# Three of four blocks split, instead of two, in layers three and four of a graph network

## The edit

The number of split blocks of a tile in layers three and four goes from two to three (`SPLIT = 3`). The copy of ScalarE and the subtraction of VectorE cover 3 x 512 columns instead of 2 x 512; TensorE makes two plain fp32 instructions and nine split products in a tile, instead of four and six. The upper and lower halves of the source are made for three blocks of four. The buffers of the split tile, still four deep, are 48 KB per partition instead of 32 KB. They are laid over `t_hi` to `t_lo2` and over `dst_row`, which the attention layer uses and which is moved next to them.

```diff
         src_lo = sb("src_lo", [P, BLOCKS, D], F32R)
+        SPLIT = 3
+        with nc.sbuf_tensor("split_hi_t", [P, 4, SPLIT, C], F32R) as split_hi_t:
+            with nc.sbuf_tensor("split_lo_t", [P, 4, SPLIT, C], F32R) as split_lo_t:
+                pass
...
         t_lo2 = sb("t_lo2", [P, LAG, C], F32R)
+        dst_row = sb("dst_row", [P, N])
         kept = nc.dram_tensor("kept", [GROUPS * TILES * P, B * C], F32, kind="Internal").ap()
         nat_a = sb("nat_a", [P, BLOCKS, D])
         nat_b = sb("nat_b", [P, BLOCKS, D])
-        dst_row = sb("dst_row", [P, N])
...
-                    for q in (0, 1):
+                    for q in range(B - SPLIT):
                         nc.tensor.matmul(acc[:, :], nat[:, k * B + q, :], ring[:, k % SLOTS, q, :], start=opens and q == 0, stop=False)
...
-                    for q in (2, 3):
+                    for q in range(B - SPLIT, B):
                         jb = k * B + q
-                        hi, lo = split_slot(t_hi2, t_hi, k)[:, q - 2, :], split_slot(t_lo2, t_lo, k)[:, q - 2, :]
+                        hi, lo = split_hi_t[:, k % 4, q - B + SPLIT, :], split_lo_t[:, k % 4, q - B + SPLIT, :]
...
-                blk = slice(k * B + 2 * (p > L0), (k + 1) * B)
+                blk = slice(k * B + (B - SPLIT) * (p > L0), (k + 1) * B)
...
-                    nc.scalar.activation(split_slot(t_hi2, t_hi, k), ring[:, k % SLOTS, 2:B, :], ACT.Copy).then_inc(split_hi, 1)
+                    nc.scalar.activation(split_hi_t[:, k % 4, :, :], ring[:, k % SLOTS, B - SPLIT:B, :], ACT.Copy).then_inc(split_hi, 1)
...
-                    nc.vector.tensor_tensor(split_slot(t_lo2, t_lo, k), ring[:, k % SLOTS, 2:B, :],
-                                            split_slot(t_hi2, t_hi, k).bitcast(F32), ALU.subtract).then_inc(split_lo, 1)
+                    nc.vector.tensor_tensor(split_lo_t[:, k % 4, :, :], ring[:, k % SLOTS, B - SPLIT:B, :],
+                                            split_hi_t[:, k % 4, :, :].bitcast(F32), ALU.subtract).then_inc(split_lo, 1)
```

## What the kernel has to compute

```python
h = relu(layernorm(x)); x = x + gated_gnn(h)            # adj @ h, then a GRU cell
h = relu(layernorm(x)); x = x + attention(h)            # weights from adj.T, then adj.T * weights @ H
h = relu(layernorm(x)); x = x + gcn(h)                  # relu(((d*adj_hat*d) @ h) @ W), d = degree**-0.5
h = relu(layernorm(x)); x = x + hyperbolic(h)           # adj @ (gamma*XW) over adj @ (gamma-1), norms, artanh, tanh
```

## Baseline

| | before |
|---|---|
| time, median of 3 runs | 1298.16 us (1297.28 to 1299.05) |
| the profiled execution's own time | 1298.2 us |
| its span in the profile | 1296.4 us |
| PE busy, whole span | 1207.9 us (93%) |
| DVE busy, whole span | 860.3 us (66%) |
| ACT busy, whole span | 687.6 us (53%) |
| 785 to 1035 us (layer three): PE, DVE, ACT busy | 244.13, 157.39, 131.64 us of 250; 283 GB/s |
| 1035 to 1285 us (layer four): PE, DVE, ACT busy | 246.48, 111.57, 105.39 us of 250; 226 GB/s |
| granted TensorE clock in both stretches | 1.00 |

### Its profile

How to read it: one execution, slowest core, us unless ns; L and a number is a source line. 1 busy time by engine, 2 the same in 40 slices (tenths; PEclk the granted TensorE clock), 3 DMA queues, 4 the chain that set the end, 5 groups by cost and what they waited for, 6 DMA issues and landing times. The chain is left out here.

```text
span 1296.4 us, 19478 instructions
## 1 busy us (share of the span) xinstructions
PE 1207.9 (93%) x5388; PEld 693.8 (54%) x5388; DVE 860.3 (66%) x1706; ACT 687.6 (53%) x1589; POOL 399.9 (31%) x372
## 2 busy tenths in 40 slices
PE   5799999999998899999999889999999999999995
PEld 4677777777777333333333346666665544444442
DVE  6756656656656989999999945666666444444442
ACT  3576666666667546565564134555555534444442
POOL 4644435444434222333233872111123100000000
PEclk8899999999999999999999999999999999999998
DMA  9699999999999557666676558888877677766761
GB/s 336 232 317 347 345 342 348 349 339 339 344 344 348 184 171 232 204 197 194 209 226 198 191 173 294 295 294 297 296 283 273 226 256 245 236 240 236 251 236 47
DMA packets 115531, 340.74 MB, mean 263 GB/s; under 512 B 7728, under 2 KB 17200, under 8 KB 99120
## 3 DMA queue, kind: packets, MB, share of 16 engines
q1 hardware_dynamic: 108672, 337.67, 75.9%
q10 hardware_dynamic: 6832, 2.76, 0.8%
HBM read 271.19 MB, written 69.21 MB: 263 GB/s over the span
## 5 line engine op out<-in xcount | busy, mean ns | idle before, releaser
L1026 DVE TENSOR_TENSOR t_lo<-t_ps,t_hi 128x512 fp32r<-128x512 f32 x256 | 172.0, 687 | 147.0 <-ACT t_hi L715 146.7
L446 PE MATMUL acc_ps<-att_p,nat_a 128*128 128x512 f32 x512 | 241.3, 607 | 25.5 <-POOL att_p L1161 16.0
L981 DVE TENSOR_TENSOR t_lo<-ring,t_hi 128x1024 fp32r<-128x1024 f32 x128 | 161.9, 1266 | 132.3 <-ACT t_hi L652 127.0
L1136 POOL TENSOR_TENSOR t_out<-t_hi,t_lo 128x512 f32<-128x512 f32 x128 | 167.1, 1308 | 194.7 <-DVE t_lo L1026 187.5
L652 ACT ACTIVATE t_hi<-ring 128x1024 fp32r<-128x1024 f32 x128 | 135.0, 1055 | 135.8 <-DMA ring<-kept 135.8
L446 PEld LDWEIGHTS acc_ps<-att_p,nat_a 128*128 128x128 f32 x512 | 90.5, 189 | 170.0 <-issue 126.8
L715 ACT ACTIVATE t_hi<-t_ps 128x512 fp32r<-128x512 f32 x256 | 149.3, 605 | 35.8 <-PE t_ps L483 33.6
L483 PE MATMUL t_ps<-ident,ring 128*128 128x128 f32 x1024 | 156.8, 278 | 8.5 <-DMA ring<-in_adj_dram 8.5
L483 PEld LDWEIGHTS t_ps<-ident,ring 128*128 128x128 f32 x1024 | 130.6, 143 | 42.7 <-issue 9.4
L1017 DVE SCALAR_TENSOR_TENSOR att_w<-t_ps,exp_ms,ring 128x512 f32<-128x512 f32 x224 | 153.1, 740 | 0.0
L1161 POOL TENSOR_TENSOR att_p<-att_w,ring 128x512 f32<-128x512 f32 x64 | 85.4, 1334 | 206.9 <-DVE att_w L1017 196.0
(11 more groups left out here) (169 smaller groups left out, 1551.6 us busy)
## 6 DMA issues: line engine op xcount, KB each, us to landing
ring<-in_adj_dram SPq DMA_DIRECT2D x128, 1024.0 KB, 6.0
ring<-kept SPq DMA_DIRECT2D x128, 1024.0 KB, 4.8
kept<-t_out SPq DMA_DIRECT2D x128, 512.0 KB, 8.0
x_all<-in_x_dram SPq DMA_DIRECT2D x8, 256.0 KB, 9.0
out_dram<-x_new ACTq DMA_DIRECT2D x8, 256.0 KB, 5.5
w_nat<-in_L_gnn_W_ih_dram ACTq DMA_DIRECT2D x1, 192.0 KB, 5.7
w_nat<-in_L_gnn_W_hh_dram ACTq DMA_DIRECT2D x1, 192.0 KB, 6.6
w_nat<-in_L_gnn_W_msg_dram ACTq DMA_DIRECT2D x1, 64.0 KB, 2.8
```

Of the source, the lines that this page charges most:

```text
L446: nc.tensor.matmul(acc_ps[:, :], nat_a[:, jb, :], att_p[:, jb % PBUFS, :], start=jb == 0, stop=jb == BLOCKS - 1).then_inc(att_mm, 1)
L981: nc.vector.tensor_tensor(split_slot(t_lo2, t_lo, k), ring[:, k % SLOTS, 2:B, :], split_slot(t_hi2, t_hi, k).bitcast(F32), ALU.subtract).t ...
L1026: nc.vector.tensor_tensor(t_lo[:, jb % LAG, :], t_ps[jb % LAG][:, :], t_hi[:, jb % LAG, :].bitcast(F32), ALU.subtract).then_inc(lo_ready, 1)
L1136: g_.tensor_tensor(t_out[:, k % 2, jb % B, :], t_hi[:, jb % LAG, :].bitcast(F32), t_lo[:, jb % LAG, :].bitcast(F32), ALU.add).then_inc(hal ...
```

## Forecast, written ahead of the run

Layers three and four were taken as bound by TensorE, layer three nearly as much by a VectorE chain; 1298.2 - 10 + 9 - 1 + 1 = 1297 us, 8 times in 10 between 1286 and 1306 us.

## Measured

Slower: a run takes 0.63% more time than it did.

The changed kernel takes 1306.56 us, the median of 20 runs (1299.78 to 1310.20), against 1297.97 us before (1296.02 to 1302.66, 20 runs). The ratio is 1.0063, with a 95% interval from 1.0052 to 1.0074: it is slower by 0.6%. The profiled execution has a span of 1304.0 us, against 1296.4 us before.

A forecast was written before the change was run, and what follows sets the result against it.

The forecast's parts named there:

- TensorE's saving for each tile: Layers three and four, stored tile without tail work: three blocks split cost TensorE 2.93 us instead of 3.10, 0.17 us less.
- Layer four gains about 10 us: Layer four: VectorE idles 2.4 to 3.7 us before subtractions, so some 10 us are gained after small new waits.
- the 1 us for wider source halves: Source preparation: making the source halves wider costs about 1 us once.
- Layer three's later groups lose 9 us to a chain on VectorE: Layer three, seven groups with this tail: a group goes from 29.0 to about 30.3 us, 9 us lost.
- three longer subtractions: Layer three, VectorE from norms to sum: each 1.23 us subtraction grows about 0.6 us, the stretch by 1.8 us.
- some 0.3 to 0.5 us given back before them: Layer three, from sum to norms: TensorE reaches the weight product one block earlier, which can give back 0.3 to 0.5 us.
- The first group of layer three gains 1 us: Layer three's first group, which has another tail, should gain about 1 us.
- The way to the slower side that was named: Layer three: ScalarE's longer copies lie between transposed rows and norms; group 31.5 us, time about 1306 us; slower had 0.34.

## Afterwards

### Why the prediction missed

The forecast was 1297 us, gain and loss nearly cancelling, in a range from 1286 to 1306 us. The kernel takes 1306.56 us, 8.6 us more than before. The main cause is layer three, where VectorE's longer subtractions make the groups longer by more than TensorE saves: with three blocks split in layer three alone the kernel took 1313.65 us, 16.0 us more than the 1297.65 us before, and with three blocks split in layer four alone 1289.6 us, 8.0 us less.

**TensorE's saving for each tile, from two plain fp32 instructions fewer and three split products more: right.** Forecast 3.10 to 2.93 us; measured 2.94 us between tiles.

**Layer four gains about 10 us: right in kind, too large in sum.** Its seven later groups went from 35.65 to 34.29 us, 9.5 us in all, with VectorE still waiting for TensorE by 2.5 us at the end of each. Its first group, in which layer three's last tail runs, lost 2.2 us (37.69 us instead of 35.50), of which the forecast had at most the 1 us for wider source halves. With GpSimd's lower halves of the source back at two blocks this group took 36.31 us, against 37.45 us at the same granted clock of 1.00: that 1 us was right in size, though it is not all of the loss.

**Layer three's later groups lose 9 us to a chain on VectorE: the size was right, the chain incomplete.** The forecast had three longer subtractions between the norms that GpSimd hands over and the sum of the two accumulators of the group, 1.8 us, less some 0.3 to 0.5 us given back before them: 30.3 us for a group. Measured: 30.23 us for the usual one, and 9.6 us for the seven. Both agree in part by luck. The stretch from norms to sum grew by 1.4 us, not 1.8, since each subtraction grew by 0.53 us (1.23 to 1.76 us), not by the forecast's 0.6 us, and since the sum had waited a little for TensorE before. The stretch from the sum to the norms gave back only 0.1 us, because a fourth subtraction, that of tile 2, holds up GpSimd's first step of the normalisation, which took 1.62 us instead of 1.09. And of the 9.6 us, 1.6 us are one group at a lower clock, which the forecast did not have; the last of the seven lost only 0.2 us. With the subtractions of tiles 2, 3 and 4 kept at 1024 columns that step took 1.09 us and a group 29.70 us; with those of tiles 6, 7 and 0, which lie between the norms and the sum, kept short a group took 29.05 us. The Trainium skill says the same in the page "SBUF — State Buffer", section "Who interferes with whom": a VectorE instruction with two SBUF inputs contends with a GpSimd instruction that reads SBUF, and the one that comes second waits until the first is done. The trace agrees: both the subtraction and GpSimd's step end within 0.05 us of each other, at 924.43 and 924.48 us.

**The first group of layer three gains 1 us: wrong, and the step that failed.** From the start of the attention layer's last products to the first sum it took 33.82 us instead of 29.09 in the profiled executions, 4.7 us more. The forecast carried the tile's saving over to a group in which nothing is prepared ahead. There the copy and the subtraction of tile 0 start when the attention layer has ended, and the change shortens the plain work that covers them by one block, 0.86 us, and lengthens the two copies, of source and tile, and the subtraction by about 0.2, 0.4 and 0.5 us. TensorE's wait for the first lower part went from 0.56 to 2.60 us, which is these four together.

The length of the group is set later, at tile 4 (of 0 to 7). ScalarE's copy of this tile stands behind a step of the attention layer's tail that needs GpSimd's normalisation. VectorE reaches this normalisation 1.4 us later, and beside the longer subtractions its first two steps on GpSimd took 1.62 and 2.33 us instead of 1.09 and 1.80. TensorE began the split products of tile 4 at 21.03 us behind the attention layer's last products, after a wait of 2.03 us; before, it began them at about 17.8 us, without a wait. In three other kernels with the same program up to here the clock fell at tile 0, TensorE came to tile 4 some 1.5 us later and waited only 0.53 to 0.56 us, and yet it went on at 21.03 to 21.05 us and the group took 32.2 us. So 3.1 of the 4.7 us are the later tile 4.

The other 1.6 us are the granted clock behind it: from there to the sum it was 0.87 on average and took 12.79 us, against 1.00 and 11.16 us in those three. In a fourth such kernel TensorE went on at 21.90 us and the group took 33.05 us, so it varies from one execution to another. The forecast's 1 us for wider source halves is not the cause here: with GpSimd's lower halves back at two blocks the kernel took 1305.97 us, as slow as the changed one, and the two waits stayed at 2.46 and 1.71 us.

**What the forecast left out: TensorE's clock.** Behind the new waits the granted clock fell in some groups: 0.57 on average over 3.7 us after the wait at tile 4, and 0.88 over 14 us in one later group, which took 31.83 us instead of 30.23. With unread products in both waits of the later groups, so that TensorE stood for 0.38 and 0.18 us instead of 1.25 and 1.91, no later group was long (30.76 us for the first of the seven, 30.25 us at most for the others) and the kernel took 1302.71 us, 3.9 us less (3.6 us less if each is taken against the kernel before on its own chip). In the profiled executions of the three kernels that have the change's program in these groups, without such products, one, two and three of the seven were long, by 1.3 to 1.7 us each, about 3 us in the mean. This bears the 3.6 to 3.9 us out, but that they lie wholly in these groups is not shown: of the 4.1 us between the two profiled executions only 1.4 us do. The Trainium skill tells of it in the page "TensorE: Matmul & The Clock Gate", section "HAM oscillation — how this bites in real kernels": waits inside a loop, there for transfers, let TensorE's clock fall, and what follows runs slow. The runs agree as to the kind, here with waits for VectorE. They also show that not every such wait is followed by a fall: in the profiled execution one long group of seven was. The longer of the two waits seems to be the one that matters, though only single executions say so: with waits of 1.24 and 1.37 us (tiles 2, 3 and 4 kept short) none of seven groups was long, and with none ahead of the weight product and 1.90 us ahead of the transposes (tiles 6, 7 and 0 kept short) two were.

With three blocks split in layer three alone, the profiled execution was 15.8 us longer than that before. Its trace places 11.3 us in the seven later groups, 8.4 us of them the chain and 2.9 us two groups at a lower clock, 3.1 us in the first group, 1.1 us ahead of layer three, where the program is unchanged, and 0.3 us in layer four.

The way to the slower side that was named, ScalarE's copies coming to lie between the transposes and the norms with 31.5 us for a group and 1306 us in all, gives nearly the measured time by another mechanism. ScalarE still waited 0.21 us for TensorE's product at that place (1.23 us before), and an undisturbed group stayed at 30.23 us.

What stays open: why the kernel with tiles 6, 7 and 0 kept short, whose usual groups are the shortest of all changed kernels, took 1303.9 us. Its profiled execution, at 1297.92 us the fastest of its ten runs, already had two groups at a lower clock; that the others had more is not shown. And why the kernel with tiles 2, 3 and 4 kept short gained 8.8 us over the changed one, where its shorter groups account for 3.7 us and the long group that it did not have for 1.6 us, is open too.

### What to carry to other kernels

Where two engines end a loop at the same time, moving work from one to the other can turn the gain into the other's loss, here 1.25 us for each group in place of a saving of 1.4 us: trace the chain that closes the loop through every engine, the small steps of GpSimd beside two-input VectorE work included. Price the first round of each stage by itself, since there the preparation is not hidden (here it cost 3.1 us and more where 1 us of gain was forecast), and look for the wait that ends last: the longer wait at tile 0 did not set the length of the group, the one at tile 4 did. And where the change makes TensorE wait, add something for its clock, or fill the wait.

### What the runs showed of the hardware

- GpSimd's addition on 128x4 numbers took 1.09 us beside a VectorE subtraction of 1.19 us and 1.62 us beside one of 1.73 us: it ended with it in both cases. In the attention layer, while VectorE ran a step that reads PSUM and one tile in SBUF, the same addition took 0.20 us (first line below, at 733.23 us after the change). It goes the other way too: at the start of layer four, four normalisations on VectorE took 3.93 us beside GpSimd's subtraction for the source, and 1.12 us elsewhere.

```profile
733.23 0.20 POOL L1082 TENSOR_TENSOR rstd<-mv,ln_eps 128x4 f32<-128x4 f32 x1
```

```profile
1017.57 3.93 DVE L752 TENSOR_SCALAR h_new<-x_new,mv,rstd 128x128 f32<-128x128 f32 x4 [1.25 <-POOL rstd L1088]
```

- A kernel with more TensorE work can be faster: three unread fp32 products in each later group of layer three brought 1306.56 us down to 1302.71 us and the spread of the runs from 10.4 us (20 runs; 9.8 us for the first seven of them) to 4.0 us (7 runs).
- A plain fp32 product of 128x512 took TensorE 0.86 us, as two instructions, and an fp32r product 0.23 us, so that three fp32r products at 0.69 us are cheaper for TensorE. At the lower clock the same fp32r product took 0.43 us (960.12 to 960.54 us, after).
